# Graph layer on one core: routed edge weights multiplied on ScalarE, 36 turns with five scattered chunks a step

### What is the reference?

```python
def _L0_gnn_ref(x, row, col, norm, edge_attr, W, b):
    msg_x = norm[:, None] * x[col]
    agg = segment_sum(msg_x, row, num_segments=N_NODES)
    msg_e = norm[:, None] * edge_attr
    agg_e = segment_sum(msg_e, row, num_segments=N_NODES)
    out = concatenate([agg, agg_e], axis=1)
    return out @ W + b
h = maximum(_layernorm(x, axis=-1), 0.0)
x = x + _L0_gnn_ref(h, src, dst, edge_weight, edge_attr_32, W, b)
```

### What was edited?

The routed share grows from 32 to 36 turns, and a scattered group shrinks from six chunks to five (two batches of three and two): there are 179 groups of 640 edges where there were 162 of 768, and no group is left for the turn that drains. The place one-hots of the window sums (`make_L`) are made by one comparison for a whole batch, without the weight; the weight multiplies the other operand, in place, on ScalarE (`weigh`, one instruction for each block of 128 nodes). The lists of pieces are reordered: the last window sum of a step moves into the next step, and its outputs and additions move along. The rest of the diff fits the tables of edge ranges and the scatter counts to the new sizes.

```diff
-CH = 6
+CH = 5
-BATCHES = [(0, 3), (3, 3)]
+BATCHES = [(0, 3), (3, 2)]
-TURNS = 32
+TURNS = 36
...
+            def weigh(n, par, j):
+                h0, k = HB[j]
+                s = j // PER
+                act.wait_ge(D_set, n * STEPS + s + 1)
+                for i in range(k):
+                    at = XT[0:SLOTS, (par + s) % 2, h0 + i - HIS[s], :]
+                    last = act.activation(at[:, 0:P], at[:, 0:P], ACT.Copy, scale=at[:, WIN_R + D:WIN_R + D + 1])
+                last.then_inc(weighed, 1)
...
@@ ScalarE, one step
-                    if s and two:
-                        copy_Mr(n, par, j - 1)
-                    elif before:
-                        copy_Mr(n - 1, 1 - par, NB - 1)
                     if scatters(n, s):
                         copy_Ms(n, s, 0)
                     if two:
                         copy_T(n, par, s)
                     if scatters(n, s):
                         copy_rows(n, s, 0)
+                    if s and two:
+                        copy_Mr(n, par, j - 1)
+                    elif before:
+                        copy_Mr(n - 1, 1 - par, NB - 1)
+                    if scatters(n, s):
                         copy_Ms(n, s, 1)
+                    if two:
+                        weigh(n, par, j)
...
                     if scatters(n, s):
                         copy_rows(n, s, 1)
                     if two:
+                        weigh(n, par, j + 1)
                         copy_Mr(n, par, j + 1)
                     if scatters(n, s + 1):
                         scale(t + 1, (s + 1) % STEPS, (par + s + 1) % 2)
                     if routes:
                         keep_slots(n, par, s)
+                    if two:
+                        weigh(n, par, j + 2)
...
@@ VectorE
-            def make_LW(n, par, j):
+            def make_L(n, par, j):
                 h0, k = HB[j]
                 s = j // PER
+                at = h0 - HIS[s]
                 dve.wait_ge(Mr_ready, n * NB + j - 1)
-                for i in range(k):
-                    at = XT[0:SLOTS, (par + s) % 2, h0 + i - HIS[s], :]
-                    last = dve.scalar_tensor_tensor(LW[0:SLOTS, (par + 1 + j) % 2, i, :], ramp[0:SLOTS, :], at[:, XW - 1:XW],
-                                                    at[:, WIN_R + D:WIN_R + D + 1].to_broadcast([SLOTS, P]), ALU.is_equal, ALU.mult)
-                last.then_inc(LW_set, 1)
+                dve.tensor_tensor(L_r[0:SLOTS, (par + 1 + j) % 2, 0:k, :], ramp[0:SLOTS, :].unsqueeze(1).to_broadcast([SLOTS, k, P]),
+                                  XT[0:SLOTS, (par + s) % 2, at:at + k, XW - 1:XW].to_broadcast([SLOTS, k, P]), ALU.is_equal).then_inc(L_set, 1)
...
                     if s and two:
-                        add_O(n, j - 1)
+                        add_O(n, j - 2)
...
+                    if s and two:
+                        add_O(n, j - 1)
...
-                    if two:
-                        add_O(n, j)
-                        make_LW(n, par, j + 2)
                     if scatters(n, s + 1):
                         make_S(t + 1, (s + 1) % STEPS, (par + s + 1) % 2)
+                    if two:
+                        make_L(n, par, j + 2)
                     if prep and s == STEPS - 1:
                         make_pos(n + 1, 1 - par)
                     if two:
-                        add_O(n, j + 1)
+                        add_O(n, j)
...
@@ TensorE, window_sum and one step
-                pe.wait_ge(LW_set, n * NB + j + 1)
+                pe.wait_ge(weighed, n * NB + j + 1)
+                pe.wait_ge(L_set, n * NB + j + 1)
...
                     if s and two:
-                        window_out(n, half, par, j - 1)
+                        window_out(n, half, par, j - 2)
...
                     if scatters(n, s):
                         messages(n, s, 0)
+                    if s and two:
+                        window_sum(n, par, j - 1)
+                    elif before:
+                        window_sum(n - 1, 1 - par, NB - 1)
+                    if scatters(n, s):
                         sum_same(n, par, s, 1)
                     if routes:
                         route(n, par, k + 1)
+                    if s and two:
+                        window_out(n, half, par, j - 1)
...
                     if routes:
                         route(n, par, k + 3)
-                    if two:
-                        window_sum(n, par, j + 2)
-                        window_out(n, half, par, j + 1)
```

More of the change, by code:

```diff
@@ L43, in gnn_kernel @@
     NG = -(-S_EDGES // GROUP)
-    HALF_NG = NG // 2
+    HALF_NG = -(-NG // 2)
+    NG2 = 2 * HALF_NG
+    PARTS = 2 * TURNS
     PAD = NG * GROUP - S_EDGES
@@ L61, in gnn_kernel @@
     COUNTS = [(0, 2), (2, 2), (4, 1)]
-    BASES = TURNS + NG
+    BASES = TURNS + NG2
     ZCOL = NP * F // P // 8
     RAMP = -(-N // WIN_S)
-    assert F == P and D == 32 and FULL_P == P - 1 and 0 <= PAD < GROUP and 4 * TURNS == P and NG % 2 == 0 and TURNS * STEPS < NG <= TURNS * STEPS + STEPS
+    assert F == P and D == 32 and FULL_P == P - 1 and 0 <= PAD < GROUP and PARTS <= P and NG % 2 == 1 and TURNS * STEPS - STEPS < NG <= TURNS * STEPS
     tables = [nc.dram_tensor(f"table{r}", (NP, F), F32).ap() for r in range(TABLES)]
@@ L69, in gnn_kernel @@
     w_last = nc.dram_tensor("weights_of_last_group", (GROUP,), F32).ap()
-    src_dram = nc.dram_tensor("src_by_chunk_rows", (NG * GROUP,), F32).ap()
-    ends_dram = nc.dram_tensor("ends_of_parts", (2, P + NG), I32).ap()
+    src_dram = nc.dram_tensor("src_by_chunk_rows", (NG2 * GROUP,), F32).ap()
+    ends_dram = nc.dram_tensor("ends_of_parts", (2, PARTS + NG2), I32).ap()
     ctx = ExitStack()
@@ L127, in gnn_kernel @@
         zeros = sb("zeros", [P, ZCOL], F32)
-        dst_r = sb("dst_r", [P, PE_EDGES // 4], I32)
+        dst_r = sb("dst_r", [PARTS, PE_EDGES // 2], I32)
         dst_s = sb("dst_s", [HALF_NG, 2, GROUP], I32)
         ends = sb("ends", [P, 2, 3], I32)
-        ends_bc = sb("ends_bc", [P, 2, P + NG], I32)
+        ends_bc = sb("ends_bc", [P, 2, PARTS + NG2], I32)
         base0 = sb("base0", [P, BASES], F32)
@@ L185, in gnn_kernel @@
         at = 2 * WIDE * XW
-        LW = area_x[:, at:at + 2 * 4 * P].rearrange("p (s h c) -> p s h c", s=2, h=4)
+        L_r = area_x[:, at:at + 2 * 4 * P].rearrange("p (s h c) -> p s h c", s=2, h=4)
         at += 2 * 4 * P
@@ L277, in gnn_kernel @@
         T_set = sem("T_set")
-        LW_set = sem("LW_set")
+        D_set = sem("D_set")
+        weighed = sem("weighed")
+        L_set = sem("L_set")
         Mr_ready = sem("Mr_ready")
@@ L289, in gnn_kernel @@
                   (q_set, NG), (X_set, NG), (XW_set, NG), (S_set, NG), (Ms_ready, 2 * NG), (Ms_set, 2 * NG), (Y_ready, 2 * NG),
-                  (rows_set, 2 * NG), (later_set, NG), (index_set, NG), (sent, NG), (slot_taken, TURNS * STEPS + 2 * (TURNS - 2)),
+                  (rows_set, 2 * NG), (later_set, NG), (index_set, NG), (sent, NG), (slot_taken, NG - STEPS + 2 * (TURNS - 2)),
                   *((s, TURNS) for s in (u_set, lo_set, block_set, H_set, second_set, pay_set, rank_set, rel_set, far_set, pos_set)),
@@ L293, in gnn_kernel @@
                   (OH_set, PE_CH * TURNS), (R_ready, PE_CH * TURNS), (SL_set, STEPS * TURNS),
-                  (T_ready, STEPS * (TURNS + 1)), (T_set, STEPS * (TURNS + 1)),
-                  *((s, NB * (TURNS + 1)) for s in (LW_set, Mr_ready, Mr_set, O_ready, O_added))]
+                  *((s, STEPS * (TURNS + 1)) for s in (T_ready, T_set, D_set)),
+                  *((s, NB * (TURNS + 1)) for s in (weighed, L_set, Mr_ready, Mr_set, O_ready, O_added))]
         def scatters(n, s):
             return not isinstance(n, int) or n * STEPS + s < NG
+        adds = STEPS * CH
+        pair_adds = [len(range(r, 2 * adds, TABLES)) for r in range(TABLES)]
+        table_adds = [TURNS // 2 * pair_adds[r] - len([c for c in range(2 * adds - TURNS * adds + NG * CH, 2 * adds) if c % TABLES == r]) for r in range(TABLES)]
         def after(eng, s, value):
@@ L394, in _ @@
             for a in range(2):
-                sp.dma_start(ends_dram[a, 0:P].unsqueeze(1), ends[:, a, 0:1]).then_inc(ends_out, 16)
-                sp.dma_start(ends_dram[a, P:P + NG].rearrange("(p r) -> p r", r=2), ends[0:HALF_NG, a, 1:3]).then_inc(ends_out, 16)
+                sp.dma_start(ends_dram[a, 0:PARTS].unsqueeze(1), ends[0:PARTS, a, 0:1]).then_inc(ends_out, 16)
+                sp.dma_start(ends_dram[a, PARTS:PARTS + NG2].rearrange("(p r) -> p r", r=2), ends[0:HALF_NG, a, 1:3]).then_inc(ends_out, 16)
             load_redges(0, 0)
@@ L428, in turn @@
                         load_rwindow(par, n)
-                    sp.wait_ge(index_set, n * STEPS + s + 1)
-                    sp.sem_inc(slot_taken, 1)
                     if not fixed or scatters(n + 1, s):
+                        sp.wait_ge(index_set, n * STEPS + s + 1)
+                        sp.sem_inc(slot_taken, 1)
```

(74 more changed lines are left out.)

### What did one profiled run look like?

How to read it: one execution, slowest core, us unless ns; L and a number is a source line. 1 busy time by engine, 2 the same in 40 slices (tenths; PEclk the granted TensorE clock), 3 DMA queues, 4 the chain that set the end, 5 groups by cost and what they waited for, 6 DMA issues and landing times.

```text
span 2177.6 us, 50643 instructions
## 1 busy us (share of the span) xinstructions
PE 1771.1 (81%) x14437; PEld 1578.5 (72%) x14437; DVE 1766.9 (81%) x4539; ACT 1102.8 (51%) x2581; POOL 1676.5 (77%) x997
## 2 busy tenths in 40 slices
PE   2588888898888889888888888888888888889870
PEld 2477777787777778777777877777787777777860
DVE  5589888888787888879788887878788787888844
ACT  3365545555554555545454554545455454555520
POOL 3188888888887887878788787878878787888850
PEclk8799999999999999999999999999999999999975
DMA  8655555555555555555555555545545555555426
GB/s 240 192 94 90 81 82 88 78 82 89 82 84 81 83 79 83 81 79 90 79 79 85 77 81 79 90 78 80 85 76 86 80 83 79 89 74 84 54 25 238
DMA packets 302323, 198.01 MB, mean 91 GB/s; under 512 B 111012, under 2 KB 268981, under 8 KB 301480
## 3 DMA queue, kind: packets, MB, share of 16 engines
q0 software_dynamic: 139968, 63.11, 32.0%
q1 hardware_dynamic: 160396, 126.30, 21.0%
q10 hardware_dynamic: 1626, 4.59, 0.7%
HBM read 114.20 MB, written 80.31 MB: 89 GB/s over the span
## 4 chain that ended last, share of the span: by engine, by line
PE 66%; DVE 18%; issue 9%; DMA 1%; ACT 1%; SPq 1%; DVEq 1%
PE Mr_ps L1052 18%; PE Or_ps L1062 16%; PE R_ps L1029 10%; DVE area_x L824 9%; PE Ms_ps L994 9%; PE Ys_ps L1004 9%; PE TC_ps L1043 4%; DVE xb_sb L832 3%; DVE OH L810 1%; DVE xb_sb L955 1%; DVE rank L796 1%; PE TC_ps L1018 1%; DVE area_g L752 1%; DMA area_g<-table 1%; PE TC_ps L1016 1%
## 5 line engine op out<-in xcount | busy, mean ns | idle before, releaser
L651 POOL DMA_INDIRECT table<-area_g,index x972 | 1655.5, 1703 | 419.7 <-issue 231.4
L1052 PE MATMUL Mr_ps<-area_x 125*128 125x128 f32 x3136 | 471.2, 289 | 212.0 <-DVE area_x L824 207.3
L1052 PEld LDWEIGHTS Mr_ps<-area_x 125*128 125x128 f32 x3136 | 391.7, 193 | 308.2 <-DVE area_x L824 294.1
L832 DVE TENSOR_TENSOR xb_sb<-xb_sb,Or_ps 128x384 f32<-128x384 f32 (+1 forms) x480 | 281.8, 587 | 244.2 <-PE Or_ps L1062 243.9
L1062 PE MATMUL Or_ps<-G_r,area_x 128*128 128x128 f32 x3136 | 455.8, 285 | 9.6 <-DVE xb_sb L832 9.6
L824 DVE SCALAR_TENSOR_TENSOR area_x<-ramp,area_x 125x128 f32<-125x128 f32 x1568 | 451.5, 345 | 0.0
L1029 PE MATMUL R_ps<-OH,pay 128*101 128x512 bf16 (+1 forms) x1920 | 446.6, 342 | 3.2 <-DVE OH L810 2.4
L543 ACT COPY area_x<-Mr_ps 128x384 f32<-128x384 f32 (+1 forms) x480 | 243.4, 507 | 390.5 <-PE Mr_ps L1052 356.3
L1062 PEld LDWEIGHTS Or_ps<-G_r,area_x 128*128 128x128 f32 x3136 | 402.2, 197 | 11.2 <-issue 10.5
L810 DVE TENSOR_SCALAR OH<-wide,pos,valid 128x1226 bf16<-128x1226 f16 x640 | 386.5, 605 | 0.1
L994 PE MATMUL Ms_ps<-area_g,X_s 128*97 128x128 f32 x1944 | 282.3, 282 | 68.3 <-issue 63.5
(11 more groups left out here) (114 smaller groups left out, 1015.6 us busy)
## 6 DMA issues: line engine op xcount, KB each, us to landing
src_bc<-src_by_chunk_rows SPq DMA_DIRECT2D x162, 384.0 KB
ea_s<-in_edge_attr_dram SPq DMA_DIRECT2D x162, 96.0 KB
table<-area_g,index POOLq DMA_INDIRECT x972
ea_r<-in_edge_attr_dram SPq DMA_DIRECT2D x32, 320.0 KB
table<-zeros SPq DMA_DIRECT2D x3, 3136.0 KB, 15.3
G_s<-g_rows SPq DMA_DIRECT2D x162, 32.0 KB, 3.4
area_h<-table SPq DMA_DIRECT2D x7, 448.0 KB, 7.0
area_x<-table SPq DMA_DIRECT2D x7, 448.0 KB, 10.8
```

What stands on the lines that cost most here:

```text
L651: pool.indirect_dma_start(tables[r], bass.IndirectOffsetOnAxis(index[:, s, k:k + 1], 0), rows[:, s, k, 0:F], None, bounds_check=bound, oob ...
L832: dve.tensor_tensor(xb_sb[:, h0:h0 + k, :], xb_sb[:, h0:h0 + k, :], Or_ps[:, 0:k * P].rearrange("p (k c) -> p k c", c=P), ALU.add).then_in ...
L1052: last = pe.matmul(Mr_ps[:, i * P:(i + 1) * P], XT[0:SLOTS, (par + s) % 2, h0 + i - HIS[s], 0:P], LW[0:SLOTS, (par + 1 + j) % 2, i, :], st ...
```

### How long did it take before?

| what | value |
|---|---|
| time, median of 3 | 2182.36 us (2181.84 to 2183.59) |
| profiled execution: its time, its span | 2179.4 us, 2177.6 us |
| TensorE busy | 1771.1 us (81%), 14437 matmuls |
| VectorE busy | 1766.9 us (81%), 4539 instructions |
| ScalarE busy | 1102.8 us (51%), 2581 instructions |
| GpSimd busy | 1676.5 us (77%), 997 instructions |
| chain that ended last | PE 66%, DVE 18%, issue 9% |

### Did it help?

Slower: a run takes 8.5% more time than it did.

The changed kernel takes 2368.97 us (median of 4, 2359.67 to 2372.35) where the kernel before took 2182.1 us: a ratio of 1.085, 95% interval 1.0815 to 1.0884, so 187 us slower.

The account below looks back on a forecast made before the run. ScalarE's in-order weighings, standing between copies that wait for TensorE, were taken to set the step at 11.4 to 12.2 us; 36 turns of 58 us and 252 us around them come to 2340 us, range 2150 to 2420.

Parts of the forecast that it names:

- The main cause: ScalarE's list in each step: ten added weighings, about 3.1 us, make it miss break-even; slower 0.77.
- The break-even of 53.4 us a turn: Middle of the kernel: 36 turns must fit in 1924 us, so 10.7 us a step instead of 12.0.
- The price of a weighing: On ScalarE: one weighing of 128 columns takes about 0.31 us, ten of them 3.1 us a step.
- ScalarE's sum: ScalarE's work in a step: weighings, copies, scaling and 1.2 us keeping of slots, about 9.5 us in order.
- The loop: Hand-overs once round a step, about 1 us per window sum: 11.4 to 12.2 us a step, 57 to 61 a turn.
- lighter one-hots take TensorE's wait away: TensorE's 1.13 us wait a step for VectorE goes, as ten multiplied one-hots of 0.29 us become three plain comparisons.
- the best case: Weighings cost ScalarE little or overlap TensorE's work well: step 10.3 us, kernel 2110 us; faster 0.20.
- The 252 us around the turns: Time around the 36 turns, added as 252 us; before, head, drain and final sums were put at 259 us.
- the loss at the old split: Forecast for weighing on ScalarE at 32 turns, six chunks: turn 59 to 62 us, kernel 2140 to 2240 us.

### Why was the prediction right?

The forecast was 2340 us, 2150 to 2420, slower; measured were 2369 us.

**The main cause, as forecast: the weighing on ScalarE.** With the same split and order but the weight multiplied on VectorE the kernel took 2190 us; with it on ScalarE, 2369 us. So 179 of the 187 us hang on where the weight is multiplied. In the middle 1200 us of the changed kernel TensorE waited 89.4 us for weighings, a wait that neither the kernel with the weight on VectorE nor the one without the weight has. Left out altogether, the kernel took 2150 us. Whether the weighing would cost less at another place in ScalarE's list was not run.

**The break-even of 53.4 us a turn was nearly right.** The forecast was that 36 turns take no longer than the 32 of before at 53.4 us each. Without the weighing the turn was 53.2 us, and this kernel is 1.4% faster than before; with the weight on VectorE the turn was (1989.2 - 93.0) / 35 = 54.2 us and the kernel 0.4% slower. These two kernels are also shorter behind the last set of routes (193.6 and 198.5 us, where the changed kernel has 214.1), which puts their own break-even at 54.1 and 53.9 us. So the larger routed share, the smaller groups and the new order are together nearly even. GpSimd's relief, 895 scatters of 128 rows in place of 972, did not shorten the kernel by itself: its list waited longer for VectorE's indices. The rows are for 600 to 1800 us, before, with the weight on VectorE, and in the changed kernel (us in total, times, longest):

```profile
POOL table L651 <- DVE index L760: 59.4, 56, 5.5
```

```profile
POOL table L671 <- DVE index L780: 95.5, 82, 4.5
```

```profile
POOL table L674 <- DVE index L783: 210.0, 90, 4.9
```

**The price of a weighing was right, ScalarE's sum too high.** Forecast 0.31 us of ScalarE each from the spacing of scalings of 64 columns and the slope of its copies; measured 0.33 us as busy time over count, and three in 0.99 us. The Trainium skill, page "ScalarE: Activation LUTs", section "What ACT_TABLE_LOAD costs", gives 186 ns + 0.833 ns an element, 93 ns more for each per-partition scale or bias read from memory, and an overlap of 93 ns between neighbours; by it a weighing of 128 columns would be an estimated 386 ns long and start 293 ns after the one before. The trace agrees: 397 ns mean, and (0.99 - 0.40) / 2 = 0.30 us apart. All of ScalarE's work in a step was put at 9.5 us; it was busy 869.01 us of the middle 1200 us, which is 8.5 us of a step of 11.8 us.

**The loop had the right length, but only some of its members.** The forecast went once round the hand-overs of a step, from place copy to messages, to three window sums with a weighing before each, to scaling and slots, and got 11.4 to 12.2 us a step; measured were 11.89 us in a step from the middle, and 58.8 us a turn in the forecast span of 57 to 61. That ScalarE's weighings and TensorE's products wait for each other is what the trace shows. But the forecast put all ten weighings of a step on this path. In the chain of waits of that step three of them are on it, for 1.00 us, beside the scaling for 1.31 us; over the whole kernel about 1.2 us a step of the 3.1 us that they take. The rest of the path is TensorE's own work, with the routing and the output products, which the forecast's list does not name. So the hit on the step is in part luck: too much of ScalarE's work stood where TensorE's was missing. ScalarE is busy 72% of the time and TensorE 87%, and yet neither could go faster: ScalarE idles while TensorE makes the next sum, and TensorE idles while ScalarE weighs. The busy shares alone would not have shown it.

**One step had the wrong cause: that lighter one-hots take TensorE's wait away.** The forecast was that the wait of 1.13 us a step for VectorE goes because VectorE no longer multiplies. It went, but with the multiplication back on VectorE it was gone too: TensorE then waited 5.0 us in the middle 1200 us, where it had waited 118.6 us before. The new order and split took it away; which of the two is not separated. In its place came two waits for ScalarE, 0.85 us for a weighing and 0.35 us for the scaling of the next group. Together they are 1.20 us a step, and 89.4 + 34.2 = 123.6 us in the middle 1200 us, so TensorE waits no less than before. The wait for the scaling is in every run with the new order, whoever weighs, and not in the kernel before; it is as large as the gap between the 10.6 us of a step without the weighing and the 10.3 us that the forecast named for the best case.

**The 252 us around the turns came out by luck.** By the same account they were 2364.3 - 36 x 58.8 = 248 us, but the terms behind it were not forecast. The head grew by 24.4 us; with two of its loads cut into shorter ones it fell by 24.3 us again. The stretch behind the last set of routes fell by 13.2 us. It goes with the split: 227.3 and 228.1 us in the two kernels with 32 turns, 193.6 to 214.3 us in the four with 36; what in the split does it was not taken apart. And the one turn of 60.1 us taken as typical was shorter than the mean of 60.7 us, so what lay around the turns before was put at 259 us where the mean gives 235 us. Why 252 and not 259 us went into the sum is not said in the forecast.

**What was underrated: the loss at the old split.** At 32 turns and six chunks, with the new order, the weighing on ScalarE cost 4.0% (2268 us), more than the 2140 to 2240 us expected for it; there the weighing of four blocks comes onto the chain as well and a step takes 12.7 us. This run has no partner with the weight on VectorE in the new order, so how much of its 86 us is the weighing and how much the order is open.

### What carries over to other kernels?

Before work is moved to an engine that looks half idle, walk once round the loop of hand-overs in which that engine stands: what is put between two copies that the other engine waits for can lengthen the step, however low the busy share. Here the weighings took 3.1 us of ScalarE a step and lengthened it by 1.1 us (58.8 us a turn with them, 53.2 us without); the other engine's own work hid the rest. Move it where the receiving engine has slack between its hand-overs, or measure it alone at the old sizes first; here, with the new order, that showed 4% lost. And when a size changes, look at the counts of rows of the loads that follow from it.

### What did the hardware show unexpectedly?

A load of 89 rows ran at the pace of one DMA engine. The change of group size made 89 rows out of 80 in two loads of the head. The issues of ScalarE's queue (start us, us for the issues of the line) and two stretches of the head (the last columns: granted clock, DMA share, GB/s):

```profile
1.93 0.24 ACTq L472 DMA_DIRECT2D dst_s<-in_dst_dram  x1
2.20 13.25 ACTq L474 DMA_DIRECT2D dst_s<-in_dst_dram  x2
...
15.48 1.25 ACTq L472 DMA_DIRECT2D src_bc<-in_src_dram  x1
16.75 24.75 ACTq L474 DMA_DIRECT2D src_bc<-in_src_dram  x2
```

```profile
20.00:30.00 10.00, 0.00 (x0) 0.00 (x0) 3.50 (x25) 0.00 (x0) 6.78 (x2) 1.00 0.11 33
30.00:40.00 10.00, 0.00 (x0) 0.00 (x0) 0.07 (x1) 0.00 (x0) 5.89 (x2) 1.00 0.06 26
```

Between 30 and 40 us the DMA share is 0.06, which is what one busy engine of 16 makes (1/16 = 0.0625), at 26 GB/s; the two issues behind each load of 89 rows took 13.25 and 24.75 us, and ScalarE and TensorE did no work in these 20 us. Split into loads of 80 and 9 rows, the same issues (L475) were short, TensorE and ScalarE worked in the first of the two stretches, and the DMA share was 0.49 and 0.85:

```profile
1.93 0.72 ACTq L473 DMA_DIRECT2D dst_s<-in_dst_dram  x2
2.68 0.85 ACTq L475 DMA_DIRECT2D dst_s<-in_dst_dram  x2
```

```profile
20.00:30.00 10.00, 7.10 (x36) 6.91 (x36) 9.93 (x39) 6.44 (x16) 7.58 (x3) 1.00 0.49 104
30.00:40.00 10.00, 0.00 (x0) 0.00 (x0) 9.18 (x44) 0.68 (x3) 2.01 (x1) 0.56 0.85 215
```

The first turn then started 24.3 us earlier, and the kernel took 2356 us where the changed one took 2369 us. The Trainium skill, page "DMA: Bandwidth & Descriptors", section "Why a DMA increments its semaphore by 16 and not by 1", says that a transfer uses the largest number of engines up to 16 that divides the row counts of both sides, so 127 partitions use one. The trace agrees: 89 is prime, and the share was 0.06.
